# A routing chain with eight-largest instructions and rounding, and another order of the last maxima and weight stores

## The edit

The two largest logits of a token and their experts come from one instruction that gives the eight largest values of a row in order and one that gives their indices (`top_two`), for each tile by itself, in the step in which its logits arrive. The choice of a portion then only compares indices. For the last two tiles these instructions read the raw logits from PSUM, behind the statistics, and GpSimd scales the eight values afterwards; it also takes over their shift. The exponentials are taken over the sorted values, so that the second weight needs no exponential of its own. A place is split into slot and lane by adding and subtracting a large constant, which rounds, in place of integer shifts, and slots are kept as multiples of 128. The codes are copied twice, as absolute values (with which `rows`, moved by one row, is addressed directly) and with their sign, and moved by two products. The weights of tiles 0 to 7 are stored ahead of the last rows, those of tiles 8 to 11 are computed in the last portion's wait for its ranks, and those of tiles 12 to 15 behind its lane comparisons.

```diff
@@ -30,6 +30,7 @@
 WB = W1 + W2
 VW = HEADS * 32 + QUADS * P
 EPS = 1e-5
+BY_P = float(3 * P * 2 ** 22)
 RW = 112
 
 
...
@@ -408,6 +408,12 @@
                     sp.wait_ge(w2_loaded, 16 * e)
                 sp.dma_start(wraw2[:, e % 2, :], wexp[e, :, W1:WB]).then_inc(w2_loaded, 16)
 
+            def store_weights(n):
+                part = PORTIONS[n]
+                sp.wait_ge(wts_made, n + 1)
+                sp.dma_start(rows[1 + part.start * P:1 + part.stop * P, D:D + 2].rearrange("(t p) c -> p t c", p=P),
+                             wts[:, part, :], allow_slow_non_contiguous=True).then_inc(wts_stored, 16)
+
             queries(2)
             maxima(0)
             queries(3)
@@ -419,20 +425,19 @@
 
                     sp.wait_ge(bT_psum, TILES)
                     load_expert(0)
+                    store_weights(0)
                 if has(-2):
                     sp.wait_ge(x1_made, 2 * (m - 1))
                     sp.dma_start(tiles_of(out, m - 2), x1[:, m % 2, :, :]).then_inc(x1_stored[m % 2], 16)
                     if m == MACROS + 1:
                         load_expert(1)
                     sp.wait_ge(xn2_made, 2 * (m - 1))
-                    sp.dma_start(tiles_of(rows, m - 2)[:, :, 0:D], xn2[:, m % 2, :, :]).then_inc(xr_stored[m % 2], 16)
+                    sp.dma_start(tiles_of(rows[1:1 + TOK, :], m - 2)[:, :, 0:D], xn2[:, m % 2, :, :]).then_inc(xr_stored[m % 2], 16)
                 if has(4):
                     queries(m + 4)
             steps(step)
-            for n, part in enumerate(PORTIONS):
-                sp.wait_ge(wts_made, n + 1)
-                sp.dma_start(rows[part.start * P:part.stop * P, D:D + 2].rearrange("(t p) c -> p t c", p=P),
-                             wts[:, part, :], allow_slow_non_contiguous=True).then_inc(wts_stored, 16)
+            for n in range(1, END + 1):
+                store_weights(n)
             for u in range(2):
                 sp.wait_ge(xg_loaded[u], 32)
             for e in range(2, E):
@@ -492,6 +497,22 @@
                 pool.tensor_tensor(mv2[:, LAST % 2, i, 3:4], mv2[:, LAST % 2, i, 2:3], half_sb[:, 0:1],
                                    ALU.pow).then_inc(rstd2_made, 1)
 
+            def last_scales():
+
+                u = LAST % 2
+                for i in range(2):
+                    pool.wait_ge(rstd2_made, LAST + i + 1)
+                    pool.tensor_scalar(mv2[:, u, i, 1:2], mv2[:, u, i, 0:1], mv2[:, u, i, 3:4], -1.0,
+                                       ALU.mult, ALU.mult).then_inc(shift2_made, 1)
+                for i in range(2):
+                    pool.wait_ge(top_placed, TILES - 1 + i)
+                    pool.tensor_scalar(top8[:, TILES - 2 + i, :], top8[:, TILES - 2 + i, :], mv2[:, u, i, 3:4], None,
+                                       ALU.mult).then_inc(scaled, 1)
+                pool.wait_ge(scaled, 2)
+                pool.tensor_tensor(r_a[:, PORTIONS[END], :], top8[:, PORTIONS[END], :],
+                                   top8[:, PORTIONS[END], 0:1].to_broadcast([P, TILES - PORTIONS[END].start, E]),
+                                   ALU.subtract).then_inc(r_shift, 1)
+
             def low_queries(m):
                 u = m % 2
                 pool.wait_ge(q_hi_made, m + 1)
@@ -577,6 +598,7 @@
                     one_hot_codes(pool, 1, 0).then_inc(pool_coded, 1)
                     for i in range(2):
                         last_rstd(i)
+                    last_scales()
                     one_hot_codes(pool, 1, 1).then_inc(pool_coded, 1)
                     pool.wait_ge(slots_made, END + 1)
                     one_hot_codes(pool, END, 1).then_inc(pool_coded, 1)
@@ -811,14 +833,12 @@
                                ACT.Copy).then_inc(xn2T_made, 1)
 
             def shares(n):
-                act.wait_ge(r_shift, 2 * n + 1)
+                act.wait_ge(r_shift, n + 1)
                 act.activation(r_ex[:, PORTIONS[n], :], r_a[:, PORTIONS[n], :], ACT.Exp).then_inc(r_exp, 1)
-                act.wait_ge(r_shift, 2 * n + 2)
-                act.activation(r_e2[:, PORTIONS[n]], r_s[:, PORTIONS[n]], ACT.Exp).then_inc(r_exp, 1)
 
             def last_norms():
                 u = LAST % 2
-                act.wait_ge(shift2_made, 1)
+                act.wait_ge(shift2_made, 2)
                 act.wait_ge(xn2_made, 2 * LAST)
                 act.wait_ge(xr_stored[u], 16 * (LAST // 2))
                 act.wait_ge(xn2T_psum, LAST - 1)
@@ -933,9 +953,10 @@
 
 
             act.wait_ge(wts_made, len(PORTIONS))
-            act.activation(r_e2[:, 0:1], lane_sb[:, :], ACT.Gelu)
+            act.activation(ln_w[:, :], lane_sb[:, :], ACT.Gelu)
             act.wait_ge(codes_psum, 1)
-            act.activation(by_expert[:, :], codes, ACT.Copy).then_inc(by_expert_made, 1)
+            for k, func in enumerate((ACT.Abs, ACT.Copy)):
+                act.activation(by_expert[:, k, :], codes, func).then_inc(by_expert_made, 1)
             split_w2(0, 0)
             act.wait_ge(pairs_made, 1)
             read_used(act)
@@ -1117,13 +1138,6 @@
                 dve.wait_ge(x1_made, 2 * LAST + i + 1)
                 dve.bn_stats(st2[:, LAST % 2, i, :], x1[:, LAST % 2, i, :]).then_inc(st2_made, 1)
 
-            def last_shift():
-
-                u = LAST % 2
-                dve.wait_ge(rstd2_made, LAST + 2)
-                dve.scalar_tensor_tensor(mv2[:, u, :, 1], mv2[:, u, :, 0], -1.0, mv2[:, u, :, 3],
-                                         ALU.mult, ALU.mult).then_inc(shift2_made, 1)
-
             done = [0]
 
             def then(ins):
@@ -1160,6 +1174,8 @@
                         masked_keys(1, n - 3)
                     if has(2):
                         maxima(m + 2, n)
+                if has(-2):
+                    tops(m - 2)
                 if has(5):
                     statistics1(m + 5)
                 for n in range(5, 8):
@@ -1176,6 +1192,7 @@
                     lanes_of(0, 0)
                 if m == LAST:
                     choose(1)
+                    shifts(1)
                     sum_up(1)
                 if has(-1):
                     for i in range(2):
@@ -1185,6 +1202,7 @@
                     ranked_consts()
                 if m == QUIET - 1:
                     choose(0)
+                    shifts(0)
                     sum_up(0)
                 if m == QUIET:
                     dve.wait_ge(xn2_made, 2 * m)
@@ -1195,36 +1213,45 @@
                     codes_of(0, 1)
                     weights(0)
 
+            def top_two(t, lg):
+
+                dve.max(top8[:, t, :], lg).then_inc(top_made, 1)
+                dve.wait_ge(top_made, t + 1)
+                return dve.max_index(top8_at[:, t, :], top8[:, t, :], lg)
+
+            def tops(m):
+
+                dve.wait_ge(lg_made, m + 1)
+                for t in (2 * m, 2 * m + 1):
+                    top_two(t, LG[:, t, :]).then_inc(top_placed, 1)
+
             def choose(n):
 
                 part = PORTIONS[n]
-                lg = LG[:, part, :]
-                wide = [P, part.stop - part.start, E]
-                bc_t = lambda a: a.unsqueeze(2).to_broadcast(wide)
-                bc_e = lambda a: a.unsqueeze(1).to_broadcast(wide)
-
-                def top(src, k):
-                    then(dve.tensor_reduce(r_m[:, k, part], src, AX.X, ALU.max))
-                    then(dve.tensor_tensor(r_b[:, part, :], src, bc_t(r_m[:, k, part]), ALU.is_ge))
-                    then(dve.tensor_tensor(r_b[:, part, :], r_b[:, part, :], bc_e(em8_sb[:, :]), ALU.mult))
-                    then(dve.tensor_reduce(r_c[:, part], r_b[:, part, :], AX.X, ALU.min))
-                    then(dve.tensor_tensor(r_o[:, k, part, :], bc_e(em8_sb[:, :]), bc_t(r_c[:, part]), ALU.is_equal))
-                dve.wait_ge(lg_made, part.stop // 2 + n // END)
-                dve.wait_ge(ld_c, 80)
-                top(lg, 0)
-                dve.tensor_tensor(r_a[:, part, :], lg, bc_t(r_m[:, 0, part]), ALU.subtract).then_inc(r_shift, 1)
-                then(dve.scalar_tensor_tensor(r_left[:, part, :], r_o[:, 0, part, :], -3e38, lg, ALU.mult, ALU.add))
-                top(r_left[:, part, :], 1)
-                dve.tensor_tensor(r_s[:, part], r_m[:, 1, part], r_m[:, 0, part], ALU.subtract).then_inc(r_shift, 1)
-                dve.tensor_tensor(r_pick[n][:, 0:part.stop - part.start, :], r_o[:, 0, part, :], r_o[:, 1, part, :],
+                size = part.stop - part.start
+                dve.wait_ge(top_placed, part.stop)
+                dve.wait_ge(ld_c, 64)
+                for k in range(2):
+                    dve.tensor_tensor(r_o[:, k, part, :], count_sb[:, 0:E].unsqueeze(1).to_broadcast([P, size, E]),
+                                      top8_at[:, part, k:k + 1].to_broadcast([P, size, E]),
+                                      ALU.is_equal).then_inc(chosen, 1)
+                dve.wait_ge(chosen, 2 * n + 2)
+                dve.tensor_tensor(r_pick[n][:, 0:size, :], r_o[:, 0, part, :], r_o[:, 1, part, :],
```

(113 more changed lines are left out.)

## The computation

```python
x = x + xattn(layernorm(x), ctx, ctx, ...)
y = layernorm(x)
logits = jnp.einsum('bsd,ed->bse', y, router_w)
probs = jax.nn.softmax(logits, axis=-1)
topk_vals, topk_idx = jax.lax.top_k(probs, 2)
out = 0
for eid in range(8):
    w = jnp.sum(jnp.where(idx == eid, vals, 0), axis=-1)
    h = gelu(y @ w1[eid].T)              # 256 -> 1024
    out = out + w[:, None] * (h @ w2[eid].T)
x = x + out
```

## Where the time went without the edit

| | |
|---|---|
| median of 3 runs | 433.78 us (431.95 to 434.36) |
| the profiled execution's own time | 433.33 us |
| its span in the profile | 431.5 us |
| TensorE busy (products) | 390.6 us, 91% |
| VectorE busy | 274.3 us, 64% |
| ScalarE busy | 237.9 us, 55% |
| GpSimd busy | 205.7 us, 48% |
| mean granted TensorE clock | 0.972 |

### Profiler output for the unedited kernel

How to read it: one execution, slowest core, us unless ns; L and a number is a source line. 1 busy time by engine, 2 the same in 40 slices (tenths; PEclk the granted TensorE clock), 3 DMA queues, 4 the chain that set the end, 5 groups by cost and what they waited for, 6 DMA issues and landing times.

```text
span 431.5 us, 9132 instructions
## 1 busy us (share of the span) xinstructions
PE 390.6 (91%) x2958; PEld 331.9 (77%) x2959; DVE 274.3 (64%) x641; ACT 237.9 (55%) x442; POOL 205.7 (48%) x189
## 2 busy tenths in 40 slices
PE   6877798999999998567999999999999989999991
PEld 2556576778778676436999999999999979999981
DVE  2887958466577659786967546644459875664420
ACT  1897566565555654524556456444457765744430
POOL 5968667382642323233255354246444655534322
PEclk9998998999999999959999999999999999999996
DMA  8505552433710111934655433632235753213222
GB/s 239 152 5 126 129 128 77 103 95 84 178 55 2 56 51 46 368 92 158 220 137 142 130 60 77 207 50 50 49 49 151 214 134 61 49 29 58 25 28 27
DMA packets 25304, 44.11 MB, mean 102 GB/s; under 512 B 6416, under 2 KB 19856, under 8 KB 22608
## 3 DMA queue, kind: packets, MB, share of 16 engines
q0 software_dynamic: 8320, 14.99, 19.0%
q1 hardware_dynamic: 13440, 25.79, 18.7%
q10 hardware_dynamic: 3504, 2.83, 2.1%
HBM read 30.73 MB, written 12.86 MB: 101 GB/s over the span
## 4 chain that ended last, share of the span: by engine, by line
PE 68%; DMA 7%; DVE 7%; ACT 6%; issue 5%; POOL 2%; SPq 0%; POOLq 0%; ACTq 0%; DVEq 0%
PE ps_s L1891 21%; PE ps_t L1908 14%; PE ps_t L1911 7%; DMA result<-big,rowtok 4%; PE ps_t L1579 3%; PE ps_s L1529 3%; DMA big<-rows,gtok 2%; DVE mx L1047 2%; PE ps_c L1873 2%; PE ps_t L1576 2%; PE ps_a L1603 2%; PE ps_a L1606 2%; PE ps_c L1603 2%; PE ps_c L1489 2%; ACT big L704 2%
## 5 line engine op out<-in xcount | busy, mean ns | idle before, releaser
L639 POOL DMA_INDIRECT result<-big,rowtok x38 | 64.0, 1683 | 111.2 <-DMA result<-big,rowtok 65.2
L1891 PE MATMUL ps_s<-xgT,KB 128*128 128x256 f32 x912 | 110.8, 280 | 3.0 <-DVE xgT L1400 3.0
L1891 PEld LDWEIGHTS ps_s<-xgT,KB 128*128 128x128 f32 x912 | 108.6, 188 | 4.2 <-DVE xgT L1400 1.7
L1047 DVE TENSOR_REDUCE mx<-ps_s 128x4 f32<-128x616 f32 x64 | 48.3, 795 | 26.8 <-PE ps_s L1529 26.7
L704 ACT ACTIVATE big<-ps_t 128x512 f32<-128x512 f32 x80 | 45.4, 594 | 24.5 <-PE ps_t L1579 20.8
L1908 PE MATMUL ps_t<-KB,HTb 128*128 x160 | 56.9, 397 | 0.0
L607 POOL DMA_INDIRECT big<-rows,gtok x38 | 44.9, 1181 | 21.9 <-issue 10.4
L931 ACT ACTIVATE big<-ps_t,wrow 128x256 f32<-128x256 f32 x38 | 18.1, 476 | 65.7 <-PE ps_t L1911 65.7
L1908 PE MATMUL ps_t<-KB 128*128 x144 | 51.9, 402 | 0.0
L1416 DVE TENSOR_TENSOR HTb<-big,HTb 128x512 fp32r<-128x512 f32 x40 | 27.6, 692 | 31.4 <-ACT big L923 31.3
L923 ACT ACTIVATE big<-ps_s 128x512 f32<-128x512 f32 x76 | 45.4, 597 | 0.0
(11 more groups left out here) (246 smaller groups left out, 718.7 us busy)
## 6 DMA issues: line engine op xcount, KB each, us to landing
VP<-in_wexp SPq DMA_DIRECT2D x8, 1024.0 KB, 5.6
big<-in_wexp SPq DMA_DIRECT2D x8, 1024.0 KB, 5.2
qd<-big SPq DMA_DIRECT2D x24, 128.0 KB, 2.2
KB<-qd POOLq DMA_DIRECT2D x6, 512.0 KB, 5.2
result<-x SPq DMA_DIRECT2D x8, 256.0 KB, 3.3
rows<-xn SPq DMA_DIRECT2D x8, 256.0 KB, 3.1
KB<-qd POOLq DMA_DIRECT2D x6, 256.0 KB, 5.9
XS<-in_x ACTq DMA_DIRECT2D x1, 1024.0 KB, 5.6
```

What stands on the lines that cost most here:

```text
L639: pool.indirect_dma_start(out, bass.IndirectOffsetOnAxis(rowtok[:, u, h:h + 1], 0), ys[:, 2 * (u % 2) + h, :], None, compute_op=ALU.add).t ...
L1047: dve.tensor_reduce(mx[:, i, :, 2 * k:2 * k + 2].rearrange("p a b -> p b a"), ps_s[n % 2][:, :, 0:2 * KEYS].rearrange("p b (h k) -> p b h ...
L1891: last = mm(ps_s[j // 4][:, j // 2 % 2, (j % 2) * PAIR:(j % 2 + 1) * PAIR], w1[:, w, k, j * P:(j + 1) * P], xgT[:, u % 2, a, k, :], start= ...
```

## Forecast, written ahead of the run

Between attention and feed-forward no engine is full; two chains, weight stores to gather and token list to fillers, end almost together. Stores gain 1.2 us, maxima cost 0.2; sum given as 1.0 to 1.5 earlier: 432.5 us, range 430.0 to 435.0.

## Timing with the edit

New time over old: 1.0106, so slower.

The changed kernel took 439.08 us (median of 3 runs, 436.15 to 439.65), 1.0106 times the kernel before, 95% interval 1.0056 to 1.0156: slower by about 5 us. A ratio here is estimated from the fast runs of both kernels, those within 1.5% of their kernel's fastest, and is not the quotient of the two medians (1.0122). The execution that was profiled took 439.08 us, with a span of 436.7 us.

The account below looks back on a forecast made before the run.

Parts of the forecast that it names:

- The last choice and the token list: Between attention and feed-forward: simpler last choice, rounding and code product bring the token list, and fillers behind it, 2.5 us earlier.
- the picks: Last four tiles' choice: maxima behind the statistics, without normalisation, leave about three short operations; about 1.7 us earlier.
- the way from them to the list: From the last choice to the token list: rounding and code product spare 1.3 us, less 0.3 for a second copy.
- The fillers behind the list: TensorE's 20 filler products, ending at 195.08 before the change, were to come 2.5 us earlier with the token list.
- The weight stores: Last softmax-weight store ahead of the first gather: out near 183.2 rather than 184.5; DMA queues still full, so 1.2 us gained.
- "The gather, and with it everything behind, moves by that.": First gather, which waited for the last weight store, and all work behind it come 1.2 us earlier.
- The maxima of tiles 0 to 11: Earlier attention steps: about 1 us more VectorE work each, mostly hidden in 17.4 us of waits; 0.2 us charged.
- The way to slower that it named: Long index operation, later score maxima hold TensorE 0.5 us or more per step, last choice gains nothing: 436 us; slower 0.14.

## Review

### Why the prediction was wrong

It forecast 432.5 us, a little faster or the same; the change made the kernel slower, 439.08 against 433.78 us, ratio 1.0106 (1.0056 to 1.0156). Its terms were 1.2 us gained at the weight stores and 0.2 us lost in attention, 1.0 in all; the upper end of its 1.0 to 1.5 us has no term.

The main cause is a matter of order, in two places, and each was undone by a run. The first is the new maxima of tiles 0 to 7. They were put between the maxima that VectorE takes of the attention scores, and delayed TensorE by 1.27 us in all, in steps 4 and 5. With them in one block ahead of the first choice, that stretch took 60.26 us as before the change (60.22) and not 61.49, and the ratio fell to 1.0052 (1.0014 to 1.0091), where the changed kernel run again had 1.0118 (1.0069 to 1.0168). The second is VectorE's first split of expert weights (two subtractions of 128x512 values, 1.28 us), which now ran over the second gather; in the traces with that order TensorE's clock was at half over most of the first feed-forward products, which cost 1.5 us. With the split moved ahead as well, the rows were there 0.35 us earlier, the clock stayed at full, and the ratio fell to 0.9988 (0.9950 to 1.0026), no difference from the kernel before. By the traces the first place is worth 1.27 us (0.29%) and the second 1.9 us (0.43%). The ratios fell by 0.66% and 0.64%, further than that, but their intervals overlap, the last of them was measured on another chip, and the kernel before, run against itself, came out at 0.9951 (0.9913 to 0.9990). So the traces show the places and their sizes, and the ratios agree in direction only.

Step by step:

- **The last choice and the token list.** The prediction said that maxima behind the statistics, fewer operations and rounding bring the token list 2.5 us earlier. Counted from the last attention transposes it came 2.9 us earlier (16.7 in place of 19.6 us). The sum was about right by two sizes that made up for each other: the picks were there 2.5 us earlier, where it said 1.7, and the way from them to the list became 0.5 us shorter, where it said 1.0. The fillers behind the list began 1.7 us earlier, not 2.5.
- **The weight stores.** It said that the last store goes out earlier, that the loads still fill the DMA queues, and that 1.2 us remain. The last store went out 2.0 us earlier, counted from the last attention transposes (12.4 in place of 14.4 us), where it meant 1.3, and its packets took 6.38 us in place of 5.40, where it took off 0.1 us. The first gather began 1.0 us earlier: near the 1.2, partly by luck.
- **"The gather, and with it everything behind, moves by that."** This step failed. The first transposes wait for the second gather. It was issued 1.2 us earlier (21.2 in place of 22.4 us after the last attention transposes), yet they came after 25.06 us, where they had come after 25.12. Two things took the gain. The first is the issue, which ran while VectorE split expert weights: it took 1.44 us, and 1.23 to 1.74 over the five traces with that order, in place of 0.96 in both traces of the kernel before, where the same split fell on the third gather and stretched that to 1.36. The issue grew with the time that the split still ran over it: by 0.27 us for 0.38, 0.48 for 0.60 and 0.78 for 0.89. With the split moved ahead it took 0.97. The Trainium skill, "SBUF — State Buffer", section "Who interferes with whom", says that a VectorE instruction with two inputs in SBUF contends with a GpSimd instruction that reads SBUF; the split has two such inputs, the gather takes its row numbers from `gtok` in SBUF, and the trace agrees (1.44 us over the split, 0.97 without). The second is the landing: behind the end of the issue the rows took 2.4 us in all six traces of the new routing in which this can be read, with the split over the gather or moved ahead, and 1.7 in both of the kernel before. The split does not explain these 0.65 us. The table that is gathered from is moved by one row in all of these kernels; no run put that back, and the cause stays open.
- **The clock behind the gathers.** The prediction had no term for the clock. In all five traces with the split over the gather the granted clock fell to half at the first feed-forward products: the changed kernel's 24 products took 4.64 us in place of 3.11, and the way to the next rows 9.16 in place of 7.64. In the two traces of the kernel before and the two with the split ahead it did not fall. So the 1.5 us go with the order of the split and the gathers. By which way stays open: with 28 fillers in place of 20, which closed TensorE's gap ahead of the transposes from 1.77 to 0.24 us, the clock still fell, and with the split ahead it stayed up over a gap of 0.77 us and the same wait of 1.51 us for the split rows.
- **The maxima of tiles 0 to 11.** The prediction gave them about 1 us of VectorE work a step and charged 0.2 us, since VectorE waited 17.4 us for score products in that part. This term was mis-sized: 1.27 us. The price of the instructions was not the error: a maximum with its index, for which the prediction's 0.5 us was a guess, took 0.35 us, and two tiles took 0.7 us in all. VectorE's idle time lies elsewhere in a step than where the instructions were put. In step 4 they stand among five maxima that run without a pause (3.71 us), and TensorE waits for the result; in steps 2 and 3 the time was made good further on (85.78 us from the first score maximum to that of step 4, and 85.73 before).
- **The way to slower that it named** (long index instructions, each step's later maxima held up by 0.5 us or more, 436 us) had the right place, and 0.6 us in each of two steps. It had the wrong reason, as the index was short, and it assumed that the last choice gains nothing.

Of the 5.2 us between the first two traces, 1.3 lie in the attention steps and 1.5 in the half clock. About 1.0 lie in the start, which varies: the first score maximum began at 24.13 and 25.31 us in two traces of the same kernel before, and with the old start put back (a small table loaded and 128 rows of zeros stored again) the changed kernel was no faster (1.0146, 1.0091 to 1.0201). The remaining 1.4 us lie in the feed-forward pairs and the last scatters; against the second trace of the kernel before they are 1.3. From the second gathered rows to the end both traces of the kernel before took 228.0 and 228.1 us, and the seven of the new routing 228.4 to 230.4. No run isolated this, and what causes it stays open.

### What to carry to other kernels

Before giving a short operation to an engine that has idle time, look at where in the step this time lies: between operations that another engine waits for, 0.7 us cost 0.6 in each of two steps here. When a chain becomes shorter, ask what else now meets it at its end; here a split that had fallen on a gather nobody waited for fell on the one that held the next stage, and moving it brought back 1.9 us, where the shortened chain had brought the first gather forward by 1.0. Count a gather by when its rows are there, not by when it starts.

### What the runs showed of the hardware

The index of the eight largest is two instructions on VectorE, of 0.09 and 0.16 us for 128x8 values, behind 0.16 us for the maximum. The Trainium skill, "VectorE: DVE Perf Modes", section "Two Vector instructions with no wait between them", lists this pair as two instructions with one input each; the trace agrees that they are two. A gather of 128 rows whose issue ran over VectorE's split of two SBUF tensors took 1.23 to 1.74 us to issue, and 0.97 without; what it took longer was 0.10 to 0.14 us less than the time for which the split still ran, over seven traces. And TensorE's clock fell to half behind fillers that ended only 0.24 us ahead of the next work, while it stayed up behind a gap of 0.77 us in another kernel, with the same wait of 1.51 us behind that work in both: the length of these gaps did not tell.
